# Attention on half rows in groups of four heads, with merged maps, in a fused two-layer kernel

## The edit

The key and query maps of each head are multiplied into the projection weights once, so that one matmul with the normed rows replaces projection, eviction and head map. Keys lie on half of the partitions for each head (64 rows, two heads in one tile) and no longer in a tile of 128 padded with zeros. The stack is transposed by groups of four heads, between the heads' scores, and only one bf16 term of the row maximum goes into it. The loops over heads are written out, with eight buffers of probabilities for two. The output is turned back by one matmul for each tile and group with a map that also carries the query map of the next step, so that the next queries come from one PSUM read. The far tokens' placement is made during the second step for the third, the gating of the experts' weights during the third for the first, and the longest rotations move from GpSimd to VectorE. A reciprocal square root takes eight VectorE operations for ten. Values are still weighed one matmul after another, one head at a time, from nine columns in place for 32 copied ones. The start-up work is dealt out anew between VectorE, ScalarE and GpSimd.

```diff
-        ks = feat[:].bitcast(BF16).rearrange("p (h n) -> p h n", h=HEADS)
+        ks = feat[:].bitcast(BF16)[:, 0:HEADS // 2 * NATT].rearrange("p (a n) -> p a n", a=HEADS // 2)
...
-            pool.memset(ks[:, :, :], 0.0).then_inc(sem("ks_zero"), 1)
...
-                act.copy(ks[STK:P, 4 * g + 1:4 * g + 4:2, :], psb[STK:P, g, 0:2 * NATT].rearrange("p (a n) -> p a n", a=2)
+                act.copy(ks[:, 2 * g:2 * g + 2, :], turned(g, g, NATT)).then_inc(sem("ks_act"), 1)
...
+                def exps(lo, hi):
+                    for h in range(lo, hi):
+                        b = h % 2
+                        if h >= NPROBS:
+                            act.wait_ge(sem("weighed"), 4 * it + (h - NPROBS) // 4 + 1)
+                        act.wait_ge(sem("st_ready"), HEADS * it + h + 1)
+                        act.activation(probs[h % NPROBS][:, 0:nj, 0:nw], ps[:, 3 * b:3 * b + nj, 0:nw], ACT.Exp
+                                       ).then_inc(sem("probs_ready"), 1)
...
+                exps(0, 2)
+                stack_copy(it, 7)
+                exps(2, 8)
+                take(0)
+                exps(8, 12)
+                take(1)
+                exps(12, 16)
+                take(2)
+                take(3)
...
-            for k, bank in ((1, 1), (0, 2), (2, 3)):
-                pe.matmul(ps[:, bank, 0:NATT], wT[:, k, :], n2T[:], start=True, stop=True).then_inc(sem("qkv"), 1)
-            def heads_map(k, srcT, bank, when, value, done):
-                pe.wait_ge(sem(when), value)
+            pe.wait_ge(sem("mod_read"), 2)
+            pe.wait_ge(sem("bias_set"), 2)
+            for k, bank, bias, done in ((1, 4, None, "kp"), (0, 7, 0, "qp"), (2, 5, 1, "vp")):
                 for j in range(NA):
-                    mm = pe.matmul(ps[:, bank, j * D:(j + 1) * D], srcT[:, j * P:(j + 1) * P],
-                                   bd[:, k, :, :].rearrange("p h o -> p (h o)"), start=True, stop=True)
+                    o = ps[:, bank, j * D:(j + 1) * D]
+                    mm = pe.matmul(o, n2T[:, j * P:(j + 1) * P], wT[:, k, :], start=True, stop=bias is None)
+                    if bias is not None:
+                        mm = pe.matmul(o, bias_b[:, bias, :], bd[:, k, :, :].rearrange("p h o -> p (h o)"), start=False, stop=True)
...
+                def half(t, h):
+                    return t[STK * (h % 2):STK * (h % 2) + STK, h // 2, :]
+                def scores(lo, hi):
+                    for h in range(lo, hi):
+                        b = h % 2
+                        pe.wait_ge(sem("max_free"), H0 + h + 1)
+                        for j in range(nj):
+                            mm = pe.matmul(ps[:, 3 * b + j, 0:nw], half(qs, h)[:, j * P:(j + 1) * P], half(ks, h)[:, 0:nw], start=True, stop=True)
+                        mm.then_inc(sem("s_ready"), 1)
...
+                def weigh_one(g, q, jk):
+                    h = 4 * g + q
+                    return pe.matmul(ps[OROW * q:OROW * q + HD + 1, 6 + g % 2, 0:nw], vpx[:, jk, h, :], probs[h % NPROBS][:, jk, 0:nw],
+                                     start=(jk == 0), stop=(jk == nj - 1))
+                def turn_out(g):
+                    pe.wait_ge(sem("o_taken"), G0 + g + 1)
+                    for j in range(nj):
+                        mm = pe.matmul(ps[:, j, 4 * OW * g:4 * OW * (g + 1)], oT[:, g, j * P:(j + 1) * P],
+                                       omap[:].rearrange("p h c -> p (h c)"), start=True, stop=True)
+                    return mm
...
+                scores(4, 8)
+                turn_maxima(0, 2)
+                scores(8, 12)
+                turn_maxima(1, 3)
+                scores(12, 16)
+                turn_maxima(2, 4)
...
+                turn_maxima(3, 5)
+                for h in range(HEADS - 2):
+                    scores_t(h + 2, h + 3)
+                    weigh(h)
+                    if it == 1 and h == 3:
+                        count("far")
+                weigh(HEADS - 2)
+                turn_out(0)
+                turn_out(1)
+                weigh(HEADS - 1)
+                turn_out(2)
+                turn_out(3).then_inc(sem("o_turned"), 1)
...
-                    heads_map(0, qT, 7, "qT", it + 2, "qp")
...
+            def next_queries(it):
+                nj = -(-WINDOWS[it] // P)
+                r = weights_of(it)
+                gs = grouped(gl_s, nj)
+                then(v.tensor_tensor(gs.rearrange("p (j h) o -> p j h o", h=HEADS), outputs(it)[:, :, :, HD + 1:OW], r, ALU.mult))
+                then(v.tensor_tensor(grouped(qp, nj), grouped(qp, nj), gs, ALU.add))
+                return r
...
+                    v.tensor_reduce(mx[:, 0:nj, h:h + 1], ps[:, 3 * b:3 * b + nj, 0:nw], AX.X, ALU.max).then_inc(sem("max_free"), 1)
+                    if h % 4 == 0 and h:
+                        stack_maxima(h // 4 - 1)
+                stack_maxima(3)
...
-                m, r = mx[:, 0:nj, :].rearrange("p j h -> p (j h)"), mr[:, 0:n]
-                for k in range(3):
-                    dst = stack[:, 0:n, 1 + k]
-                    src = m if k == 0 else r
-                    ins = v.tensor_copy(dst, src)
-                    if k < 2:
-                        then(ins)
-                        then(v.tensor_tensor(r, src, dst, ALU.subtract))
-                signal(ins, "q_stack", 2 * it + 2)
-                stack_copies(2 * it + 1, nj)
...
-                    gate_weights(0)
...
+                    read_counts("far")
+                    place("far")
+                    tile_experts("far")
...
+                gate_weights(0)
+                gates("far")
+                longest_rotations()
...
```

More of the change, by code:

```diff
@@ L54 @@
 NATT = NA * P
+NWMAX = WINDOWS[2]
+NPROBS = 8
+NPOW = N.bit_length()
 MASKED = -1e30
-RSQRT_MAGIC = float(0x5F3759DF)
+RSQRT_MAGIC = float(0x5F1FFFF9)
+RSQRT_A = 2.38924456
+RSQRT_S = 0.703952253
+RSQRT_G = float(np.sqrt(0.375 * RSQRT_S) * RSQRT_S ** 2)
+RSQRT_B = float(-10 / 3 * np.sqrt(0.375 * RSQRT_S))
+RSQRT_C = 1.875 * RSQRT_S
+QK_SCALE = float(HD ** -0.25)
 def tiles_bound(rows):
@@ L266, in build_adaln @@
         ROWS = {0: rows0, 1: rows1}
-        TURN_BANK = {"far": 0, "near": 3}
+        TURN_BANK = {"far": 3, "near": 3}
+        LOGIT_BANK = {"far": 5, "near": 2}
+        COUNT_AT = {"far": ((7, 0), (7, 256)), "near": ((3, 0), (4, 0)), "all": ((3, 0), (4, 0))}
         def tiles_before(l):
@@ new lines, in _ @@
+            pool.affine_select(out=omap[:, :, 0:HD + 1], in_=omap[:, :, 0:HD + 1], compare_op=ALU.not_equal, fill=1.0, base=0,
+                               pattern=[[-OROW, 4], [-1, HD + 1]], channel_multiplier=1).then_inc(sem("block_set"), 1)
+            pool.memset(stack[:].bitcast(F32), 0.0).then_inc(sem("stack_clear"), 1)
+            pool.wait_ge(sem("stack_clear"), 1)
+            pool.memset(stack[:, :, 1:2], -1.0).then_inc(sem("stack_clear"), 1)
+            pool.memset(vpx[:], 1.0).then_inc(sem("vpx_ones"), 1)
@@ L535, in _ @@
-            pool.wait_ge(sem("rotations"), 1)
+            c_, s_, cc, ss, t_ = ph[:, 7, :], ph[:, 6, :], turn[:, 2, :], turn[:, 3, :], turn[:, 4, :]
+            then(pool.tensor_tensor(cc, c_, c_, ALU.mult))
+            then(pool.tensor_tensor(ss, s_, s_, ALU.mult))
+            then(pool.tensor_tensor(t_, cc, ss, ALU.add))
+            then(pool.tensor_scalar(t_, t_, -0.5, 1.5, ALU.mult, ALU.add))
+            then(pool.tensor_tensor(turn[:, 0, :], c_, t_, ALU.mult))
+            then(pool.tensor_tensor(turn[:, 1, :], s_, t_, ALU.mult))
@@ new lines, in _ @@
+            for m in range(NPOW - 2):
+                if m == NPOW - 4:
+                    pool.wait_ge(sem("q_stack"), 2)
+                L = 1 << m
+                c, sn = turn[:, 0, m:m + 1], turn[:, 1, m:m + 1]
+                X, Y, tc, ts = rotx[:, 0:L], roty[:, 0:L], tmp_c[:, 0:L], tmp_s[:, 0:L]
+                pool.tensor_scalar(tc, X, c, None, ALU.mult)
+                then(pool.tensor_scalar(ts, Y, sn, None, ALU.mult))
+                then(pool.tensor_tensor(rotx[:, L:2 * L], tc, ts, ALU.subtract))
+                pool.tensor_scalar(tc, X, sn, None, ALU.mult)
+                then(pool.tensor_scalar(ts, Y, c, None, ALU.mult))
+                ins = pool.tensor_tensor(roty[:, L:2 * L], tc, ts, ALU.add)
+                if m < NPOW - 3:
+                    then(ins)
@@ L537, in _ @@
+            ins.then_inc(sem("rotations"), 1)
             scatter_rows("far", 0)
@@ L586, in softmax_exp, with stack_copy @@
+            def stack_copy(it, step):
+                g, n = step % 4, -(-WINDOWS[it] // P) * P
+                act.wait_ge(sem("stackT"), 8 * it + step + 1)
+                act.copy(qs[:, 2 * g:2 * g + 2, 0:n], turned(g, 6 + g % 2, n)).then_inc(sem("qs_act"), 1)
             def softmax_exp(it):
                 nj, nw = -(-WINDOWS[it] // P), WINDOWS[it]
[L589 to L598, removed]
@@ L773, in _ @@
-            pe.wait_ge(sem("silu_set"), 1)
-            modulation(0, 3, 4, 5)
```

(126 more changed lines are left out.)

575 lines of the change are left out of this document (236 added, 339 removed).

## The computation

```python
def step(carry, i):                       # 3 steps, 16 heads of 8
    qcur, prev, attn, cw, temp, done = carry
    qp = qcur @ lq_w.T + lq_b
    kp = k_full @ lk_w.T + lk_b
    vp = v_full @ lv_w.T + lv_b
    sq = _ln(qp, lnc_w)
    sk = _ln(kp, lnd_w)
    sq = sq * tscale
    scores = einsum('bhqd,bhkd->bhqk', sq, sk) * inv_sqrt_e
    in_win = pos < cw                     # cw starts at 256, may grow 1.1x a step
    scores = where(in_win, scores, -inf)
    probs = softmax(scores)
    out = einsum('bhqk,bhkd->bhqd', probs, vp)
    iter_out = where(in_win rows, out, 0.0)
    diff = mean(abs(iter_out - prev))     # sets the next window, and convergence
    qcur = qcur + iter_out
...
x = x + ga * attention(layernorm(x) * (1 + ca) + sa)
x = x + gb * experts_top2(layernorm(x) * (1 + cb) + sb)
x = x + ga1 * recurrence(...)
x = x + gb1 * experts_top1(...)
```

## Where the time went without the edit

| | us |
|---|---|
| median of 3 runs (lowest, highest) | 596.55 (592.22, 597.31) |
| the profiled execution, and its span | 597.31, 595.6 |
| busy PE / PEld / DVE / ACT / POOL | 373.8 / 262.0 / 330.7 / 180.8 / 193.0 |
| value weighing on PE, line 886, 256 records | 76.1 |
| row maxima on DVE, line 1488, 48 of them | 43.5 |
| scores on PE, line 860, 128 records | 38.2 |
| exponentials on ACT, line 597, 48 of them | 38.8 |
| transposes of the stack on PE, line 827, 152 of them | 17.4 |

### One profiled run, no edit

One profiled execution on the slowest core, in us unless ns is written; L12 is line 12 of the kernel. 1 busy time (PEld: TensorE's weight loads), 2 busy tenths in 40 slices (PEclk: granted clock), 3 DMA queues, 4 the chain that ended last, 5 costly groups with the idle time before them and its releaser, 6 DMA issues.

```text
span 595.6 us, 8658 instructions
## 1 busy us (share of the span) xinstructions
PE 373.8 (63%) x2164; PEld 262.0 (44%) x2165; DVE 330.7 (56%) x974; ACT 180.8 (30%) x376; POOL 193.0 (32%) x341
## 2 busy tenths in 40 slices
PE   1843698578981769249578999854506451049890
PEld 0631234424331333013378999843504451048890
DVE  7886797696019683000655555521576988126770
ACT  0020155103530114124225445411653054023540
POOL 8010003778895006730030000375120002714442
PEclk9965598556995558769978999965757855559996
DMA  2995000000000001110012222221153000233320
GB/s 59 272 362 188 0 0 2 1 0 2 0 0 0 0 1 36 53 44 0 10 53 56 60 66 70 71 66 48 40 187 148 1 0 10 100 88 79 77 65 2
DMA packets 36217, 34.55 MB, mean 58 GB/s; under 512 B 6259, under 2 KB 26949, under 8 KB 36192
## 3 DMA queue, kind: packets, MB, share of 16 engines
q1 hardware_dynamic: 32432, 26.83, 14.7%
q0 software_dynamic: 3712, 7.44, 4.4%
q10 hardware_dynamic: 48, 0.00, 0.0%
HBM read 19.92 MB, written 14.79 MB: 58 GB/s over the span
## 4 chain that ended last, share of the span: by engine, by line
PE 39%; issue 22%; DVE 19%; another core or an unknown queue 8%; DVEq 2%; ACT 2%; SPq 2%; DMA 2%; POOL 1%; ACTq 0%; POOLq 0%
PE ps L886 11%; PE ps L1001 8%; PE ps L1012 7%; DVE mx L1488 4%; PE ps L860 4%; PE ps L827 3%; PE ps L875 3%; SPq L284 2%; DVEq L1599 1%; DVE w_now L1604 1%; DVE rs_a L1127 1%; PE ps L991 1%; DMA y<-back,posu 1%; DVE rs_a L1126 1%
## 5 line engine op out<-in xcount | busy, mean ns | idle before, releaser
L460 POOL DMA_INDIRECT rows<-token_rows,posu x48 | 48.4, 1008 | 162.7 <-DVE posu L1419 82.9
L1001 PE MATMUL ps<-xsT,w_now 128*128 128x128 f32 x552 | 82.4, 297 | 23.5 <-issue 14.7
L1612 DVE TENSOR_TENSOR hb<-ps,b_in 128x512 f32<-128x512 f32 x69 | 47.5, 689 | 84.0 <-PE ps L1001 53.2
L886 PE MATMUL ps<-wide,v_now 128*32 128x309 f32 (+2 forms) x256 | 76.1, 440 | 22.2 <-ACT wide L597 10.5
L1001 PEld LDWEIGHTS ps<-xsT,w_now 128*128 128x128 f32 x552 | 73.5, 208 | 29.6 <-issue 17.7
L1012 PE MATMUL ps<-w_out,hg 128*128 x552 | 79.5, 292 | 6.0 <-issue 3.0
L1012 PEld LDWEIGHTS ps<-w_out,hg 128*128 128x128 f32 x552 | 72.7, 206 | 8.1 <-issue 8.0
L679 ACT ACTIVATE hg<-hb 128x512 f32<-128x512 f32 x69 | 43.3, 630 | 49.2 <-DVE hb L1612 46.5
L886 PEld LDWEIGHTS ps<-wide,v_now 128*32 128x32 f32 x256 | 25.7, 116 | 59.8 <-issue 20.6
L1488 DVE TENSOR_REDUCE mx<-ps 128x512 f32 (+2 forms) x48 | 43.5, 948 | 12.1 <-PE ps L860 12.1
L1454 DVE TENSOR_SCALAR den<-ps 128x48 f32<-128x48 f32 (+1 forms) x3 | 0.6, 203 | 87.6 <-PE ps L911 87.6
(11 more groups left out here) (335 smaller groups left out, 584.8 us busy)
## 6 DMA issues: line engine op xcount, KB each, us to landing
rows<-zeros SPq DMA_DIRECT2D x22, 256.0 KB, 6.3
xs<-rows SPq DMA_DIRECT2D x69, 64.0 KB
back<-ys SPq DMA_DIRECT2D x46, 64.0 KB
w_in<-in_L_ffn_w_fc SPq DMA_DIRECT2D x1, 2048.0 KB, 14.1
w_in<-in_L_ffn_W SPq DMA_DIRECT2D x1, 2048.0 KB, 8.5
rest<-rows SPq DMA_DIRECT2D x23, 65.0 KB
token_rows<-in_L_attn_x SPq DMA_DIRECT2D x1, 832.0 KB, 8.1
wmod<-in_L_wmod SPq DMA_DIRECT2D x2, 384.0 KB, 4.4
```

The source lines that it names most:

```text
L460: pool.indirect_dma_start(ROWS[l], bass.IndirectOffsetOnAxis(ap=posu[:, k, j:j + 1], axis=0), token_rows[:, j, 0:WIDTH[l]], None).then_inc ...
L886: mm = pe.matmul(ps[q * OROW:(q + 1) * OROW, 6, 0:nw], v_now[:, q, jk, :], probs[:, q % 2, jk, 0:nw], start=(jk == 0), stop=(jk == nj - 1))
L1001: mm = pe.matmul(ps[:, c % RING, n * P:(n + 1) * P], w_now[:, c % 2, n * P:(n + 1) * P], xsT[:, c % 2, :], start=True, stop=True)
L1612: v.tensor_tensor(hb[:, c % 2, :].rearrange("p (b t) -> p b t", b=NB), ps[:, c % RING, :].rearrange("p (b t) -> p b t", b=NB), b_in[:, l, ...
```

## Expected

The prediction took attention until 287 us as one chain through TensorE, VectorE and ScalarE, its bound changing by stage. From 596.5 us it took 33 between the loops and 15 of scatter stillness: 548 us, range 524 to 570.

## Timing with the edit

The edit saved 7.9% of the run time.

The changed kernel takes 550.25 us (median of 4 runs, 546.2 to 550.82), the kernel before 596.93 on the same chips. The ratio is 0.9209, with a 95% interval of 0.9133 to 0.9286. The profiled execution took 550.82 us and has a span of 549.1.

The account below looks back on a forecast made before the run.

Parts of the forecast that it names:

- the stop under the scatter: Third weighing, standing still under the scatter: moving the scatter a step earlier, written-out code and eight buffers save some 15 of 20 us.
- the start: Ahead of the first scores, 24 us lose padded key copies, the recurrence's preparations and two map stages: about 9 us.
- the ways between the steps: From a step's output to the next queries, 12.5 and 16.7 us shrink to perhaps 9 each, saving 11.
- the weighing itself: Weighing loops, bound by TensorE's f32 matmuls: nine value columns or keys on 64 partitions take nothing off them.
- The transposes: Stack transposes before and behind the scores: groups of four heads leave about 3 of 7.7 us, some 13 over three steps.
- the score loops stay: Score loops, alternating between TensorE and VectorE's maxima, were expected to stay as they were.
- The condition "one head at a time": Weighing loops: with one head at a time, the moving columns come one after another, so nothing is saved.
- The slower way out: Written-out code stalls every engine in all three steps, ending at about 614 us; slower by over 1% given 0.03.

## Review

### Why the prediction was right in its sum and wrong in two of its terms

The prediction was 548 us, 524 to 570, and the kernel took 550.25 for 596.93. The time is right; the way to it is so only in part. That the sum came this near is luck: the stop under the scatter gave back 11.8 us less than was counted, and the start gave 6.6 more, the ways between the steps 2.7 more and the weighing itself 1.9 that nobody had counted.

**The main cause.** The attention is one chain, and what got shorter are the parts between its loops: 15.6 us ahead of the first scores (55.3 to 39.7 us), 13.7 on the two ways from a step's output to the next scores (17.9 to 12.3 and 21.4 to 13.3), and 13.1 from the start of the scores to the start of the transposed scores over three steps. That makes 42.4 of the 46.5 us by which the spans differ. Three runs undid a part each. With nine sign operations, a square root and half of the key copies given back to VectorE, the first scores came 5.1 us later and the attention's output 5.7. With the next queries made by transposing and mapping the output again, the two ways grew by 2.3 and 2.8 us and the output came 5.6 later. With the stack transposed whole ahead of the scores and behind the maxima, the output came 8.6 us later. These are places in one profiled execution of each. Together they gave back about 20 of the 42; the rest is read from the two traces and was not undone by itself.

**The start: "about 9 us" was 15.6.** The prediction looked at the stretch from 31 to 55 us and counted the key copies, the recurrence's preparations and two map stages there. From the first key operation to the first scores, 31.8 to 55.3 before and 23.5 to 39.7 after, 7.2 us went, not far from its 9. What failed is that it put everything ahead of 31 us at nothing, and 8.3 went there. Nearly everything on VectorE in the start is a chain of operations of 0.15 to 0.6 us. From the copy of the transposed rows to the first key operation it took 9.6 us (22.20 to 31.79) and takes 3.5 (19.95 to 23.47). The square root of the three temperatures, ten operations of 0.2 us in a row, was not in the forecast at all.

**The transposes: "about 13" came out near that, but hardly by the order.** The prediction counted 4.0 us of them ahead of the scores and 3.7 behind, and put the gain down to the groups of four heads. Ahead of the scores nearly nothing went in the later steps: from the first transpose to the first score it takes 3.6 us in the second step and 4.2 in the third, where it took 4.0 in both. The first copy of the queries is done at 88.31, but the scores start at 90.28, 0.1 us behind the second of VectorE's four masking operations on the keys (the first line below; the second operation ends at 90.18). So the window, moved behind the stack, now holds the scores up for some 1.9 us in each of the two steps. The 13.1 us went from the start of the scores on, and the run with whole transposes gave back only 2.7 of them. Its stretches were still 10.5 us shorter than before: 6.4 behind the last maximum, where among other things one cast of 0.19 us does for five operations in 1.5, and the rest in a score loop that takes 1.01 us a head on VectorE where it took 1.11. Whether the written-out code or the keys on half of the rows did that was not tried. In the changed kernel the transposes between the heads take this back: from the first score to the last maximum its three steps need 54.3 us for 51.9. So "the score loops stay" holds only for the two together.

```profile
89.52 1.84 DVE L1551 TENSOR_SCALAR feat<-kidx,cw 1x148 bf16<-1x148 f32 x4
90.28 0.98 PE L909 MATMUL ps<-feat,qs 64*128 64x281 bf16 x6 [1.27 <-issue]
```

**Between the steps: "11" was 13.7.** Right in mechanism, a little small: it expected some 9 us to be left on each way to the finished stack, and 8.7 and 9.1 are left. The merged map accounts for 5.1 of the gain; the other 8.6 are the window and the output's difference moved behind the stack, and the shorter square root, which were not undone one by one.

**The stop under the scatter: "15 of 20 us" were 3.2.** This is the step that failed most. The prediction took the stop in the third weighing for something that another loop, written-out code and eight buffers would mostly take up. It had read 12.4 us of ScalarE's unexplained waits there; ScalarE's exponentials waited another 7.1. The stop moved with the scatter into the second weighing. With the scatter held back behind the attention, the second weighing took 36.3 us for 56.6, and the third 39.7 for 63.2 before the change. So the stop was some 23.5 us and is 20.3. It is neither the loop nor the buffers: with the scatter laid under the third step's scores, VectorE stood still 11.5 us ahead of a maximum and ScalarE 14.7 ahead of a copy, and that stage took 40.4 us for 19.9. What the engines wait for is TensorE's signal: in the changed kernel the last weighing of the second step ends at 150.59, its semaphore is raised at 163.70, and ScalarE's copy begins at 163.72.

**The weighing itself: "stays".** Right: without the stop the second weighing takes 36.3 us, before it took 37.0. Nine columns for 32 and keys on 64 rows take hardly anything off it. The condition "one head at a time" carries all the weight: with four heads' matmuls next to each other on different columns, the same work took 23.6 us for 39.6 in the third step, and the kernel 520.09 us. The changed kernel leaves some 30 us there.

**The slower way out** (stops on every engine, in all steps, by the written-out code, 614 us) did not come: without the scatter no wait of that kind is left in the attention.

What the scatter does inside the chip stays open. The profile calls the release "remote". The Trainium skill, page "Runtime: NRT & Kernel Launch", section "Instruction fetch mechanics", says that each engine's sequencer fetches its instructions in blocks of 16 KiB through a DMA queue of its own. The trace agrees in so far as it has packets of 16384 bytes on an instruction queue. A late fetch is not what these traces show: such a packet falls into the scatter of the changed kernel (at 148.97), but no instruction packet at all falls into that of the kernel before (226.5 to 259.4) or of the run with the scatter under the third step's scores (155.8 to 188.8), and both have the stops.

### What to carry to other kernels

In a chain of short operations, count the operations between the loops one by one, from the span's start on: what stands between the loops gave 42 us here, where the weighing loops gave 5, and 3 of those were the stop. Work that is moved behind a hand-over must be checked against what waits next: the window, moved behind the stack, holds up the scores. When an engine waits for no visible reason, look whether its producer's signal came when the producer was done. A stall that a trace can't explain should be taken to move with the transfer beside it until a run has shown otherwise; holding that transfer back in one run tells it at once, and also what the overlap is worth. And small matmuls that use few columns of the array are worth laying next to neighbours on other columns: that gave some 30 us here.

### What the runs showed of the hardware

- While GpSimd issues 26 indirect scatters of 128 rows, 1.27 us apart and 33 us in all, other engines wait for about 20 us of it, in pieces of 2.5 to 15.9 us: ScalarE under the weighing, VectorE and ScalarE under the scores, VectorE behind the output when the heads were woven. What they wait for is TensorE's signal. In the changed kernel that of the last weighing is recorded 13.1 us behind the matmul's end, where the first two of that step are 0.01 and 0.02 behind; in the same stretch ScalarE's own signals come 0.01 us behind their operations (147.56 and 147.57). A wait need not last until the scatter is over: one of ScalarE's ended at 181.44 with the scatter going on until 188.8. The DMA engines are only 0.16 to 0.17 busy meanwhile. Still it is cheaper to overlap: with the scatter behind the attention the kernel took 561.25 us, with the overlap 550.25.
- Four f32 matmul groups with 9 output rows each, on four groups of 32 columns, passed in 0.66 us where one after another they take 2.03; the granted clock in the third step's weighing was 0.80 for 0.92.
